# Earlier slot numbers, spread record scatters and an earlier residual store in a fused decoder layer with routed experts

### What is the reference?

```python
x = x + attention(layernorm(x))             # 32 batches x 128 tokens x 512
x = x + cross_attention(layernorm(x), ctx)  # 128 context rows per batch
t = layernorm(x).reshape(4096, 512)
top_v, top_i = top_k(softmax(t @ gate.T), 8)
top_v = top_v / sum(top_v)
pos = place of the token among those that chose the same expert
xb[expert, pos] = t[token]                  # only where pos < 192
y = down(silu(gate_part(xb)) * up_part(xb)) # 48 experts, 192 slots each
x = x + scatter_add(y * weight, token)      # only where pos < 192
```

### What does the change do?

VectorE: `max`, `no_slot` and `slot_idx` of the slots step move from behind the normalised row (L825) to places between the max-reduction and the `eps` step of the route batch; the copies of weights and token number move behind the normalised row. GpSimd: the 8 indirect DMAs, two groups of four before, are now spread: one behind `rstd3`, one behind `rstd1`, four behind `rstd2`, one behind the rotary sum, one behind `rstd_h`. The first of them waits for `weights` instead of `token`. SP: the store of the residual waits for `x2` itself and no longer for `rstd3`; the loads that stand behind it in SP's list follow it.

```diff
@@ -296,7 +296,7 @@
         rte_t = Steps(sem("route_tensor"), "xT logits counts")
         rte_a = Steps(sem("route_scalar"), "xT exp")
         rte_v = Steps(sem("route_vector"), "logits top8 rest chosen negmax pos taken")
-        slt_v = Steps(sem("slots_vector"), "wsum winv fits weights addr key slot8 none slots token")
+        slt_v = Steps(sem("slots_vector"), "wsum winv fits addr key slot8 none slots token weights")
         d_gu = [sem("gate_up_loaded0"), sem("gate_up_loaded1")]
         d_dn = [sem("down_loaded0"), sem("down_loaded1")]
         d_rows = [sem("rows_loaded0"), sem("rows_loaded1")]
@@ -427,7 +427,7 @@
             def turn(b):
                 n, c, r = b["norm"].next(), b["cross"].next(), b["route"]
                 if r.exists():
-                    sp.wait_ge(out_p.sem, out_p.after(r, "rstd"))
+                    sp.wait_ge(out_v.sem, out_v.after(r, "x2"))
                     sp.dma_start(out[bass.ds(r.index * P, P), :], x2[:, r.parity, :])\
                       .then_inc(d_x2[r.parity], 16)
                 if n.exists() and not b["norm"].first():
@@ -498,28 +498,34 @@
             def turn(b):
                 n, p, a, c, o, s = (b[k] for k in ("norm", "project", "attend", "cross", "route", "slots"))
 
-                def scatter(k0):
-
-                    for k in range(k0, k0 + 2):
+                def scatter(k0, k1):
+                    for k in range(k0, k1):
                         pool.indirect_dma_start(
                             out=records,
                             out_offset=bass.IndirectOffsetOnAxis(ap=slot_idx[:, s.parity, k:k + 1], axis=0),
                             in_=row[:, s.parity, :], in_offset=None,
                             bounds_check=SLOTS - 1, oob_is_err=False).then_inc(d_slot[s.parity], 16)
 
-
-                for steps, ready, b_, rstd, mv in ((out_p, out_v, o, rstd3, mv3), (ln1_p, ln1, n, rstd1, mv1),
-                                                   (crs_p, crs_v, c, rstd2, mv2)):
-                    if b_.exists():
-                        pool.wait_ge(ready.sem, ready.after(b_, "eps"))
-                        pool.tensor_tensor(rstd[:, :], mv[:, 1:2], neg_half[:, 0:1], ALU.pow).then_inc(steps.sem, 1)
+                def inverse_root(b_, steps, ready, rstd, mv):
+                    pool.wait_ge(ready.sem, ready.after(b_, "eps"))
+                    pool.tensor_tensor(rstd[:, :], mv[:, 1:2], neg_half[:, 0:1], ALU.pow).then_inc(steps.sem, 1)
+
+                if o.exists():
+                    inverse_root(o, out_p, out_v, rstd3, mv3)
                 if s.first():
                     pool.wait_ge(s_empty, 16)
                 if s.exists():
-                    pool.wait_ge(slt_v.sem, slt_v.after(s, "token"))
+                    pool.wait_ge(slt_v.sem, slt_v.after(s, "weights"))
                     settled(pool)
-                    scatter(0)
-                    scatter(2)
+                    scatter(0, 1)
+                if n.exists():
+                    inverse_root(n, ln1_p, ln1, rstd1, mv1)
+                if s.exists():
+                    scatter(1, 2)
+                if c.exists():
+                    inverse_root(c, crs_p, crs_v, rstd2, mv2)
+                if s.exists():
+                    scatter(2, 6)
                 if p.exists():
 
                     pool.wait_ge(rope.sem, rope.after(p, "sin"))
@@ -527,13 +533,14 @@
                         pool.wait_ge(prj_t.sem, prj_t.after(p.back(1), "kT"))
                     pool.tensor_tensor(qk_rot[:, 0:NH2, 1, :], qk_cos[:, 0:NH2, 1, :], qk_sin[:, 0:NH2, 0, :],
                                        ALU.add).then_inc(rope_p.sem, 1)
+                if s.exists():
+                    scatter(6, 7)
                 if a.exists():
                     pool.wait_ge(att_v.sem, att_v.after(a, "sqmean"))
                     pool.tensor_tensor(rstd_h[:, :], sq_mean[:, :], neg_half[:, :], ALU.pow)\
                         .then_inc(att_p.sem, 1)
                 if s.exists():
-                    scatter(4)
-                    scatter(6)
+                    scatter(7, 8)
             turns(pool, turn)
 
             def expert_turn(b):
@@ -771,11 +778,6 @@
                     dve.scalar_tensor_tensor(x2[:, r.parity, :], bank_r, xcoef[:, :], x1[:, r.parity, :],
                                              ALU.mult, ALU.add).then_inc(out_v.sem, 1)
                 if s.exists():
-                    dve.wait_ge(slt_v.sem, slt_v.after(s, "winv"))
-                    dve.tensor_scalar(row[:, s.parity, DM:TOKEN], lexp_chosen[:, :], winv[:, :], None,
-                                      ALU.mult).then_inc(slt_v.sem, 1)
-
-
                     dve.tensor_tensor(address[:, :], pos[:, :], slot_base[:, :], ALU.add).then_inc(slt_v.sem, 1)
                 if p.exists():
 
@@ -800,13 +802,27 @@
                         dve.wait_ge(att_a.sem, att_a.after(a.back(1), "exp"))
                     dve.tensor_reduce(neg_max[:, :, :], banks_s.rearrange("p s (h n) -> p s h n", n=P),
                                       AX.X, ALU.max, negate=True).then_inc(att_v.sem, 1)
+                if s.exists():
+                    dve.wait_ge(slt_v.sem, slt_v.after(s, "key"))
+                    settled(dve)
+                    dve.max(slot8[:, :], key[:, :]).then_inc(slt_v.sem, 1)
                 if r.exists():
                     dve.wait_ge(out_v.sem, out_v.after(r, "stats"))
                     settled(dve)
                     dve.bn_aggr(mv3[:, :], st3[:, :]).then_inc(out_v.sem, 1)
+                if s.exists():
+                    dve.wait_ge(slt_v.sem, slt_v.after(s, "slot8"))
+                    dve.tensor_scalar(no_slot[:, :], slot8[:, :], 0.0, 1e6, ALU.is_equal, ALU.mult)\
+                        .then_inc(slt_v.sem, 1)
                 if a.exists():
                     dve.wait_ge(att_v.sem, att_v.after(a, "max"))
                     dve.tensor_scalar_mul(neg_max_s[:, :, :], neg_max[:, :, :], INV_SCALING).then_inc(att_v.sem, 1)
+                if s.exists():
+                    dve.wait_ge(slt_v.sem, slt_v.after(s, "none"))
+                    if s.back(2).exists():
+                        dve.wait_ge(d_slot[s.back(2).parity], moved(s.back(2), 8))
+                    dve.scalar_tensor_tensor(slot_idx[:, s.parity, :], no_slot[:, :], -1.0, slot8[:, :],
+                                             ALU.add, ALU.add).then_inc(slt_v.sem, 1)
                 if r.exists():
                     dve.wait_ge(out_v.sem, out_v.after(r, "aggr"))
                     dve.tensor_scalar_add(mv3[:, 1:2], mv3[:, 1:2], EPS).then_inc(out_v.sem, 1)
@@ -825,29 +841,22 @@
                     dve.tensor_scalar(row[:, r.parity, 0:DM], x2[:, r.parity, :], mv3[:, 0:1], rstd3[:, :],
                                       ALU.subtract, ALU.mult).then_inc(out_v.sem, 1)
                 if s.exists():
-                    dve.wait_ge(slt_v.sem, slt_v.after(s, "key"))
-                    settled(dve)
-                    dve.max(slot8[:, :], key[:, :]).then_inc(slt_v.sem, 1)
+                    dve.tensor_scalar_add(row[:, s.parity, TOKEN:ROW].bitcast(I32),
+                                          token_ids[:, bass.ds(s.index, 1)], 0.0).then_inc(slt_v.sem, 1)
+                if s.exists():
+                    dve.wait_ge(slt_v.sem, slt_v.after(s, "winv"))
+                    dve.tensor_scalar(row[:, s.parity, DM:TOKEN], lexp_chosen[:, :], winv[:, :], None,
+                                      ALU.mult).then_inc(slt_v.sem, 1)
                 if n.exists():
 
                     dve.wait_ge(d_xln[n.parity], moved(n, 1))
                     if n.back(1).exists():
                         dve.wait_ge(ln1_a.sem, ln1_a.after(n.back(1), "normed"))
                     dve.bn_stats(st1[:, :], x_ln[:, n.parity, :]).then_inc(ln1.sem, 1)
-                if s.exists():
-                    dve.wait_ge(slt_v.sem, slt_v.after(s, "slot8"))
-                    dve.tensor_scalar(no_slot[:, :], slot8[:, :], 0.0, 1e6, ALU.is_equal, ALU.mult)\
-                        .then_inc(slt_v.sem, 1)
                 if n.exists():
                     dve.wait_ge(ln1.sem, ln1.after(n, "stats"))
                     settled(dve)
                     dve.bn_aggr(mv1[:, :], st1[:, :]).then_inc(ln1.sem, 1)
-                if s.exists():
-                    dve.wait_ge(slt_v.sem, slt_v.after(s, "none"))
-                    if s.back(2).exists():
-                        dve.wait_ge(d_slot[s.back(2).parity], moved(s.back(2), 8))
-                    dve.scalar_tensor_tensor(slot_idx[:, s.parity, :], no_slot[:, :], -1.0, slot8[:, :],
-                                             ALU.add, ALU.add).then_inc(slt_v.sem, 1)
                 if n.exists():
                     dve.wait_ge(ln1.sem, ln1.after(n, "aggr"))
                     dve.tensor_scalar_add(mv1[:, 1:2], mv1[:, 1:2], EPS).then_inc(ln1.sem, 1)
@@ -877,9 +886,6 @@
                     dve.wait_ge(crs_v.sem, crs_v.after(c, "stats"))
```

(3 more changed lines are left out.)

### What does the profiler show before the change?

How to read it: one execution, slowest core, us unless ns; L and a number is a source line. 1 busy time by engine, 2 the same in 40 slices (tenths; PEclk the granted TensorE clock), 3 DMA queues, 4 the chain that set the end, 5 groups by cost and what they waited for, 6 DMA issues and landing times.

```text
span 1180.2 us, 24364 instructions
## 1 busy us (share of the span) xinstructions
PE 1026.5 (87%) x6474; PEld 835.4 (71%) x6474; DVE 883.8 (75%) x2462; ACT 605.8 (51%) x1703; POOL 533.4 (45%) x529
## 2 busy tenths in 40 slices
PE   5986999999999999999999961788988788888892
PEld 4765877777777777777777740777777677777672
DVE  5775888888888888888888852576777676867672
ACT  3543545555554545555554520565656555666561
POOL 2113466565666656565656556022323222333232
PEclk9998999999999999999999965798999999999987
DMA  8994574444222121212121200699999899999983
GB/s 333 340 305 155 180 262 155 173 155 146 105 68 74 45 89 45 89 45 87 47 72 55 62 20 9 185 255 234 262 264 238 231 236 237 259 272 224 233 208 51
DMA packets 80115, 191.86 MB, mean 163 GB/s; under 512 B 23175, under 2 KB 23175, under 8 KB 79568
## 3 DMA queue, kind: packets, MB, share of 16 engines
q1 hardware_dynamic: 44112, 130.70, 34.1%
q0 software_dynamic: 31344, 40.07, 16.0%
q10 hardware_dynamic: 4624, 20.68, 5.3%
HBM read 122.30 MB, written 121.87 MB: 207 GB/s over the span
## 4 chain that ended last, share of the span: by engine, by line
issue 30%; DMA 23%; POOL 23%; DVE 10%; PE 9%; POOLq 2%; ACT 1%; DVEq 0%; SPq 0%; ACTq 0%
DMA layer_out<-qk_both,scatter_idx 20%; POOL slot_records L504 12%; POOL rstd L515 5%; DVE qk_both L912 4%; POOL layer_out L550 3%; PE ps L1094 2%; PE ps L1233 2%; POOL qk_rot L528 2%; DVE diff L907 2%; DMA w_raw<-slot_records 2%; POOL rstd_h L532 1%; PE ps L1264 1%; PE ps L1079 1%; DMA slot_records<-row,slot_idx 1%; PE ps L1084 1%
## 5 line engine op out<-in xcount | busy, mean ns | idle before, releaser
L504 POOL DMA_INDIRECT slot_records<-row,slot_idx x256 | 257.0, 1004 | 87.6 <-issue 78.9
L550 POOL DMA_INDIRECT layer_out<-qk_both,scatter_idx x96 | 135.9, 1416 | 299.7 <-DVE scatter_idx L1013 230.8
L515 POOL TENSOR_TENSOR rstd<-mv,neg_half 128x1 f32<-128x1 f32 x96 | 78.1, 814 | 169.1 <-DVE mv L853 91.3
L1094 PE MATMUL ps<-w_high,xn_high 128*128 128x512 f32 x384 | 114.0, 418 | 0.7 <-ACT xn_high L564 0.7
L603 ACT ACTIVATE probs<-ps,neg_max_s 128x128 f32<-128x128 f32 x256 | 90.1, 377 | 37.8 <-DVE neg_max_s L809 37.8
L1233 PE MATMUL ps<-w_high 128*128 128x192 f32 x576 | 92.5, 283 | 19.1 <-DVE w_low L999 18.9
L1094 PE MATMUL ps<-w_low,xn_high 128*128 128x512 f32 x384 | 108.5, 405 | 0.0
L1094 PE MATMUL ps<-w_high,xn_low 128*128 128x512 f32 x384 | 108.2, 403 | 0.0
L1233 PEld LDWEIGHTS ps<-w_high 128*128 128x128 f32 x576 | 79.2, 197 | 35.8 <-issue 34.3
L564 ACT ACTIVATE xn_t<-ps 128x512 f32<-128x512 f32 x64 | 38.4, 599 | 106.1 <-PE ps L1079 106.1
L1246 PE MATMUL ps<-ident,w_raw 96*128 96x96 f32 x384 | 44.1, 261 | 55.1 <-DMA w_raw<-slot_records 55.1
(11 more groups left out here) (164 smaller groups left out, 2554.6 us busy)
## 6 DMA issues: line engine op xcount, KB each, us to landing
gu_sb<-in_gate_up SPq DMA_DIRECT2D x48, 768.0 KB, 7.5
dn_both<-in_down_proj SPq DMA_DIRECT2D x48, 512.0 KB, 4.8
slot_records<-dn_both ACTq DMA_DIRECT2D x1, 20196.0 KB, 94.0
w_raw<-slot_records SPq DMA_DIRECT2D x48, 420.8 KB, 7.8
x_ln<-in_x SPq DMA_DIRECT2D x32, 256.0 KB, 2.7
x_res<-in_x SPq DMA_DIRECT2D x32, 256.0 KB, 3.0
ctx_t_sb<-in_ctx_t SPq DMA_DIRECT2D x32, 256.0 KB, 3.4
ctx_sb<-in_ctx_rows SPq DMA_DIRECT2D x32, 256.0 KB, 4.1
```

The costliest lines, as they stand in the source:

```text
L504: pool.indirect_dma_start(out=records, out_offset=bass.IndirectOffsetOnAxis(ap=slot_idx[:, s.parity, k:k + 1], axis=0), in_=row[:, s.parit ...
L515: pool.tensor_tensor(rstd[:, :], mv[:, 1:2], neg_half[:, 0:1], ALU.pow).then_inc(steps.sem, 1)
L550: pool.indirect_dma_start(out=out, out_offset=bass.IndirectOffsetOnAxis(ap=scatter_idx[:, d.parity, h:h + 1], axis=0), in_=y[:, d.parity, ...
L1094: last = pe.matmul(dst, left[:, c, :], right[:, m, c, :], start=(n == 0 and c == 0), stop=(n == 2 and c == KC - 1))
```

### What were the times without the change?

| what | value |
|---|---|
| median of three runs | 1176.3 us (1175.43 to 1176.81) |
| the profiled execution | 1181.88 us, span 1180.2 us |
| busy in the span: PE, DVE, ACT, POOL | 1026.5, 883.8, 605.8, 533.4 us |
| busy in the 400 us from 180 to 580: PE, DVE, ACT, POOL | 391.04, 346.89, 209.74, 239.83 us |
| granted TensorE clock in that stretch | 1.00 of full speed |
| busy in the 40 us from 660 to 700: PE | 29.68 us |
| 256 indirect DMAs to `slot_records` (L504): GpSimd busy, idle just before | 257.0, 87.6 us |
| 96 inverse square roots of L515: GpSimd busy, idle just before | 78.1, 169.1 us |

### What was expected?

TensorE, busy 391 of 400 us, was taken to bound the steady turn, with VectorE and GpSimd hand-overs ordering the rest. 1176.3 - 4 (turns) - 2 (drain) + 5 (first slots turn) = 1175.3 us; predicted 1175 us, 1166 to 1184.

### Faster or slower?

Change in run time: +1.4%.

| what | before | after |
|---|---|---|
| median, timed beside each other | 1175.58 us (10 runs) | 1193.4 us (10 runs) |
| ratio, 95% interval | | 1.0139, 1.0106 to 1.0172 |
| the profiled execution, span | 1181.88 us, 1180.2 us | 1200.96 us, 1199.2 us |
| busy 180 to 580 us: PE, DVE, POOL | 391.04, 346.89, 239.83 us | 386.02, 339.88, 231.26 us |
| two successive turns late in the first stage (`rstd_h` to `rstd_h`) | 20.37, 20.45 us | 20.79, 21.07 us |

The kernel became slower by 1.4%, about 16 us.

A forecast was written before the change was run, and what follows sets the result against it.

The forecast's parts named there:

- about 4 us won in the turns: Steady turns: each was to gain about 0.15 us, over 28 turns 4 us.
- the drain: End of the pipeline, where GpSimd's DMAs set the pace: was to gain some 2 us.
- about 5.0 us with the hand-overs, against 5.1 us now: Steady turn, from the written row's start through two indirect DMAs, `rstd1` and `rstd2`: about 5.0 us instead of 5.1.
- The way to a slower kernel that the forecast had named: `rstd1` takes 0.97 us; second normalised tile 0.3 us later in each of 28 turns; about 1188 us with the 5 us.
- The first slots turn: `rstd1` and `rstd2` also wait for the blank records, VectorE's work behind them comes after: about 5 us lost, once.
- The wait that was to go: VectorE idle 0.82 us before the normalised row, until an indirect DMA lands; without it, row 0.1 to 0.2 us earlier.
- The earlier store and loads meet no wait of VectorE's: SP's store of the residual and the loads behind it, issued earlier: no VectorE wait met, no term in the sum.

### Why was the prediction wrong?

**What was forecast, and what the kernel did.** The forecast was 1175 us, no change that counts: about 4 us won in the turns and 2 us in the drain, 5 us lost in the first turn that has slots. The kernel took 1193.4 us instead of 1175.58, a ratio of 1.0139 (1.0106 to 1.0172).

**The main cause: two indirect DMAs put ahead of `rstd1` and `rstd2`.** VectorE waits for these roots in the middle of every turn, between the written row and the second normalised tile. Over the 27 turns behind the first two slots turns the kernel lost 13.0 us (565.62 against 552.62 us), and 9.8 us of them lie in that stretch (145.05 against 135.21 us). With the two DMAs behind the roots again and the store late as before the change, the kernel took 0.9998 of the time before (0.9964 to 1.0032); with the store late and the two DMAs ahead, 1.0116 (1.0024 to 1.0208). In the profiled runs of these two kernels the difference is 5.0 us from the first indirect DMA to the second slots turn's `rstd_h` (33.07 and 28.03 us), 10.4 us over the 27 turns (565.99 and 555.58 us) and 0.4 us in the drain: 15.8 us in all, of the size of the loss. (The spans of the two differ by only 4.2 us, 1187.8 and 1183.6, mainly because the second stage, in which the kernels do the same, took 435.3 and 445.1 us; over all profiles it took 433.7 to 452.2 us.) Putting the two DMAs back is not enough by itself: with the store still early that kernel took 1.0134 (1.0077 to 1.019), since three indirect DMAs then end the turn and the written row waits 20.1 us in all for their landing (3.1 us with the store late).

**The step that failed: "about 5.0 us with the hand-overs, against 5.1 us now".** The forecast laid out GpSimd's work between the written row and the second normalised tile as 0.8 us for row, token and weights, 1.25 for the first DMA, 0.54 for `rstd1`, 1.25 for the second DMA, 0.97 for `rstd2`. Measured in a steady turn of the changed kernel, of the same kind as the forecast's turn: 0.77, then 0.89 us from the end of the weights at 429.42 to the start of the DMA at 430.31, 1.07 for the DMA up to the next start, 0.58, 0.18 and 1.07 for the second DMA, 0.58, and 0.13 to the tile, 5.27 us. The mis-sized term is the first DMA: 1.96 us from its release, not 1.25. An indirect DMA that GpSimd reaches behind a root starts 0.19 us after it; this one, for whose wait GpSimd stood idle, started 0.89 us after the wait's end, and 0.89 to 0.91 us in 29 of the 32 slots turns. `rstd2` was shorter than forecast, 0.58 us and not 0.97, so that the sum was off only by 0.27 us; that it came so near is luck. The way to a slower kernel that the forecast had named, `rstd1` at 0.97 us, did not come: `rstd1` took 0.58 us. The stretch thus took 0.18 us longer than before (5.27 against 5.09 us) instead of 0.1 us less. Successive turns alternate between two kinds; with VectorE's part in both, late turns took 20.63 and 20.84 us with the DMAs behind the roots and 20.79 and 21.07 us with them ahead.

**A pause that the old order hid.** In the middle of the stage and again at its end, before and after the change, GpSimd pauses about 2 us ahead of an indirect DMA with no wait recorded. GpSimd's timeline of the kernel before:

```profile
397.22 1.04 POOL L504 DMA_INDIRECT slot_records<-row,slot_idx  x1 [0.19 <-issue]
400.33 0.97 POOL L504 DMA_INDIRECT slot_records<-row,slot_idx  x1 [2.07 <-issue]
...
404.82 1.05 POOL L532 TENSOR_TENSOR rstd_h<-sq_mean,neg_half 128x4 f32<-128x4 f32 x1
```

There the pause lies among the four DMAs behind `rstd2` and uses up the idle time ahead of `rstd_h`, which mostly waits 2.1 us for VectorE: that turn took 20.17 us, the next 20.76 us. After the change it lies ahead of `rstd2`:

```profile
408.00 0.58 POOL L511 TENSOR_TENSOR rstd<-mv,neg_half 128x1 f32<-128x1 f32 x1
410.68 1.04 POOL L503 DMA_INDIRECT slot_records<-row,slot_idx  x1 [2.09 <-issue]
411.74 0.58 POOL L511 TENSOR_TENSOR rstd<-mv,neg_half 128x1 f32<-128x1 f32 x1
```

and that turn took 23.18 us, 2.1 us above its neighbours of 21.08 and 21.07 us. The forecast had no term for it. In this turn and in the last one, which holds the second pause, the stretch from the written row to the tile is 2.15 and 2.57 us longer than before, nearly half of the 9.8 us. The same shows at the end of the stage, where with the store late the last four turns took 82.15 us with the DMAs ahead of the roots and 78.13 us with the DMAs behind. Of the 10.4 us that the place of the DMAs cost in the 27 turns, 4.0 us lie in these four, 1.9 us in the turn of the pause (23.37 and 21.49 us), and the rest, 4.5 us or 0.2 us each, in the 22 ordinary turns.

**The first slots turn: right in sign, about right in size.** Five us were forecast for `rstd1` and `rstd2` behind the wait for the blank records. From the first indirect DMA to the second slots turn's `rstd_h` the changed kernel took 32.3 us, the one before 28.5: 3.8 us more. With the old order in this one turn alone the ratio was 1.0084 (1.0059 to 1.0109) where the change's is 1.0139, but that kernel's profiled run shows only 1.9 us less in this stretch, so the share of this turn is not settled.

**The wait that was to go: read from a turn that is not typical.** The forecast took 0.82 us of idle time ahead of the written row, ended by a landed DMA, from a turn at 207 us. In the kernel before only seven early turns and the last five wait for a DMA there; from about 290 us on the row waits 0.46 to 0.56 us, for `rstd3`. The bytes of the indirect DMAs tell it too: 2.05 MB in the turn at 220 us, 0.20 MB in the one at 323 us, since an expert that has its 192 tokens takes no more. For most turns there was nothing to win, and VectorE's three short operations ahead of `eps` cost in full: `rstd_h` to the written row went from 7.35 us (303.04 to 310.39) to 7.61 us with VectorE's part changed and the DMAs behind the roots (471.19 to 478.80), and in turns of the other kind from 7.51 to 7.94 us. So in an ordinary late turn the row came 0.26 to 0.43 us later, not 0.1 to 0.2 us earlier, and this is the larger part of the 0.5 us that such a turn lost. Over all 27 turns it counts for less, 2.2 us (206.57 against 204.37 us), because the early and the last turns did lose their wait and gained 3.1 us here. With VectorE's part alone the kernel took 1.0045 (0.999 to 1.0099), which is not clear of nothing.

**"The earlier store and loads meet no wait of VectorE's": wrong as a reason, harmless in the outcome.** With the early store alone the kernel took 1.0544 (1.046 to 1.0628): store and loads slow the landing of the four indirect DMAs that end the turn there, and the written row waits for that landing 88.2 us in all, 13.6 us before. The changed kernel is spared: only one indirect DMA still ends its turn, and its row never waits for a landing; with the store late it took 1.0116, with the store early 1.0139, inside each other's intervals. I had looked for waits on what the loads bring, and not for what else was on the DMA engines when they moved.

**The drain** came as forecast: from the last `rstd_h` to the start of the last indirect DMA 44.4 us instead of 46.2, 1.8 us less.

### What carries over to other kernels?

Work moved ahead of a small operation that another engine waits for has to fit into the idle time there together with its start: measure the start in a row where the engine truly stood waiting, not where it came from other work. Before spreading or moving transfers, read the same wait in an early, a middle and a late turn, because the data can change what a turn moves. A change made of several parts can hold two that hide each other, as the spread DMAs hide the cost of the early store here: try each part with and without the others.

### What did the runs show of the hardware that was not expected?

- An indirect DMA started 0.19 us after a root and 0.30 us after another indirect DMA, but 0.89 us after a wait for which GpSimd stood idle; a root for which GpSimd stood idle started 0.09 us after the `eps` that it waited for (427.22 to 427.31). The Trainium skill, "DMA: Bandwidth & Descriptors", section "SWDGE vs HWDGE vs iDMA", says that GpSimd computes the descriptors of such a DMA in software; no run here takes the 0.89 us apart.
- The same root on 128x1 values takes 0.54 to 1.08 us. It took 0.97 us where it ran beside VectorE's 128x512 product of two tiles (`rstd2` before), and 0.58 us where that product had just ended (433.21 in the changed kernel). The Trainium skill, "GPSIMD Engine Reference", section "Key points", names contention for memory interfaces that GpSimd shares with VectorE when VectorE reads two inputs from SBUF; these two durations agree with it.
- The pause of about 2 us (1.66 to 2.23 us) stands in all eight profiles ahead of the same two indirect DMAs, the 114th and the 226th of the 256, 112 apart, though the first of them started anywhere from 400 to 443 us and the second from 683 to 749 us. So it goes with the number of DMAs issued, or with the place in the program, and not with the time. What GpSimd does in it is not recorded; it was not tested and stays open.
